# Uneven chunks, and one DRAM round trip for each chunk instead of each pair, in a recommender tower

### What is the reference?

```python
e = stack([tbl_f[ids[:, f]] for f in range(39)], axis=1)        # 512 x 39 x 16
z0 = einsum('bid,bjd->bdij', e, e).reshape(B, D, 39 * 39)
cur0 = relu(einsum('bdk,kl->bld', z0, W0))                      # l = 128
next_h, direct0 = split(cur0, 2, axis=1)                        # 64 and 64
z1 = einsum('bid,bjd->bdij', e, next_h).reshape(B, D, 39 * 64)
cur1 = relu(einsum('bdk,kl->bld', z1, W1))
z = sum(concatenate([direct0, cur1], axis=1), axis=-1)          # 192 a sample
h = concatenate([z, dense_ctx], axis=1)
y = relu(relu(h @ W_top1 + b_top1) @ W_top2 + b_top2) @ W_top3
```

### What does the change do?

The chunks become 18, fifteen times 32, and 14 samples, so there are 17. Three chunks are picked by matmuls, and gathered in 6, 11 and 11 indirect DMAs; the others in 10, and the last in 5. From the fourth chunk on each has a DRAM tensor of its own and is loaded alone, by five indirect DMAs; `x` has four places of one chunk where it had two of a pair. Five gathers of the chunk after next now go ahead of a load, where it was four. The first layer of the second chunk comes after five units of the first, that of the third before all units of the second; each of these picks is put just ahead of it. The warm-up has 11 matmuls, where it had 18. Instructions take only the columns of their chunk.

```diff
-SB = NC // D
-CH = B // SB
+SIZES = [18] + [32] * 15 + [14]
+CH = len(SIZES)
...
-GATHERS = 10
-PICKED = 4
-PICK_GATHERS = 11
+PICKED = 3
+GATHERS = [6, 11, 11] + [10] * 13 + [5]
...
-L0_AT = 3
-AHEAD = 4
+L0_AT = [5, 0] + [3] * (CH - 3)
+AHEAD = 5
-WARM_UP = 18
+WARM_UP = 11
-XS = 2
-PC = 2 * NC
+XS = 4
...
-LATE = B - SB
+LATE = FIRST[CH - 1]
...
-        x = sb("x", [P, XS, POS, PC])
+        x = sb("x", [P, XS, POS, NC])
...
-            def load_pair(m):
-                for c in (2 * m, 2 * m + 1):
-                    pool.wait_ge(x_stored[c % ES], stored_of(c))
-                pool.wait_ge(prod_ready, unit1(2 * (m - XS) + 1, U1 - 1) + 1)
+            def load_x(c):
+                pool.wait_ge(x_stored[c % ES], stored_of(c))
+                if c >= XS:
+                    pool.wait_ge(prod_ready, unit1(c - XS, U1 - 1) + 1)
                 for a in range(POS):
                     pool.indirect_dma_start(
-                        out=x[:, m % XS, a, :], out_offset=None, in_=x_pair[m][0:F, :],
+                        out=x_at(c)[:, a, :], out_offset=None, in_=x_rows[c][0:F, :],
...
-            for m in range(2, CH // 2):
-                load_pair(m)
-                for c in (2 * m + 2, 2 * m + 3):
-                    if c < CH:
-                        gather(c, AHEAD if c % 2 == 0 else 0, GATHERS)
-                if 2 * m + 4 < CH:
-                    gather(2 * m + 4, 0, AHEAD)
+            for c in range(PICKED, CH):
+                load_x(c)
+                if c + 1 < CH:
+                    gather(c + 1, AHEAD, GATHERS[c + 1])
+                if c + 2 < CH:
+                    gather(c + 2, 0, AHEAD)
...
-            pick(1)
             pe.wait_ge(w1_in, 16)
             for c in range(CH):
-                if 2 <= c + 1 < PICKED:
-                    pick(c + 1)
                 for k in range(U1):
-                    if k == L0_AT and c == 0:
-                        pe.wait_ge(x_ready[1], POS)
-                    if k == L0_AT and c + 1 < CH:
+                    if c + 1 < CH and k == L0_AT[c]:
+                        if c < 2:
+                            pick(c + 1)
+                            pe.wait_ge(x_ready[c + 1], POS)
                         for k0 in range(U0):
                             contract0(c + 1, k0)
                     contract1(c, k)
```

More of the change, by code:

```diff
@@ L19 @@
 NC = 512
-SB = NC // D
-CH = B // SB
+SIZES = [18] + [32] * 15 + [14]
+CH = len(SIZES)
+FIRST = [sum(SIZES[:c]) for c in range(CH)]
+WIDTHS = [D * size for size in SIZES]
 PARTS = 3
-GATHERS = 10
-PICKED = 4
-PICK_GATHERS = 11
-IDS = PICKED * PICK_GATHERS + (CH - PICKED) * GATHERS
+PICKED = 3
+GATHERS = [6, 11, 11] + [10] * 13 + [5]
+IDS = sum(GATHERS)
+IDS_AT = [sum(GATHERS[:c]) for c in range(CH)]
 TAIL_P = PARTS * F
 TAIL_F = 4
-TAIL_ROWS = GATHERS
+TAIL_ROWS = 10
 TAIL_END = TAIL_P + TAIL_ROWS
@@ L109, in tower @@
         b2_sb = sb("b2_sb", [P, M2])
-        e = sb("e", [P, ES, PICK_GATHERS * D])
-        x_pair = [None, None] + [nc.dram_tensor(f"x_pair{m}", [FR, PC], F32, kind="Internal").ap()
-                           for m in range(2, CH // 2)]
-        x = sb("x", [P, XS, POS, PC])
+        e = sb("e", [P, ES, max(GATHERS) * D])
+        x_rows = [nc.dram_tensor(f"x_rows{c}", [FR, WIDTHS[c]], F32, kind="Internal").ap()
+                  if c >= PICKED else None for c in range(CH)]
+        x = sb("x", [P, XS, POS, NC])
         h_direct = sb("h_direct", [P, 2, NC])
@@ L132, in tower @@
         x_ps = [h1_ps + [acc1[1]], [acc1[1], acc0[1]] + h1_ps[:3], h1_ps[3:] + h1_ps[:3] + h1_ps[3:]]
-        x_ps.append(x_ps[2])
         ids_in = sem("ids_in")
@@ L171, in unit0, with has_tail, loaded_of @@
         def unit0(c, k):
-            return k if c == 0 else U0 + (c - 1) * (U0 + U1) + L0_AT + k
+            return k if c == 0 else U0 + (c - 1) * (U0 + U1) + L0_AT[c - 1] + k
         def unit1(c, k):
-            return U0 + c * (U0 + U1) + k + (U0 if k >= L0_AT and c + 1 < CH else 0)
+            return U0 + c * (U0 + U1) + k + (U0 if c + 1 < CH and k >= L0_AT[c] else 0)
         def x_at(c):
[L178 to L182, removed]
+            return x[:, c % XS, :, 0:WIDTHS[c]]
+        def has_tail(c):
+            return PARTS * GATHERS[c] < SIZES[c]
         def gathered_of(c):
-            return 16 * sum(PICK_GATHERS if n < PICKED else GATHERS for n in range(c % ES, c + 1, ES))
+            return 16 * sum(GATHERS[c % ES:c + 1:ES])
         def stored_of(c):
-            return X_STORED * len([n for n in range(c % ES, c + 1, ES) if n >= PICKED])
-        def loaded_of(m):
-            return 16 * (m // XS)
+            return 16 * sum(PARTS + (2 if has_tail(n) else 0) for n in range(c % ES, c + 1, ES) if n >= PICKED)
+        def loaded_of(c):
+            return 16 * len([n for n in range(c % XS, c + 1, XS) if n >= PICKED])
         def spread_of(c):
             return H_IN * (c // 2 + c % 2)
-        X_STORED = 16 * (PARTS + 2)
         H_IN = 16 * 2
@@ L211, in _ @@
                 sp.wait_ge(gathered[c % ES], gathered_of(c))
-                rows = x_pair[c // 2][:, c % 2 * NC:(c % 2 + 1) * NC]
                 for r in range(PARTS):
[L214 to L218, removed]
+                    first = r * GATHERS[c] * D
+                    width = min(GATHERS[c] * D, WIDTHS[c] - first)
+                    sp.dma_start(x_rows[c][0:F, first:first + width],
+                                 e[r * F:(r + 1) * F, c % ES, 0:width]).then_inc(x_stored[c % ES], 16)
+                for n in range(2 if has_tail(c) else 0):
+                    first = (PARTS * GATHERS[c] + n) * D
                     at = n * TAIL_F * D
                     sp.dma_start(
-                        rows[:, first:first + D].rearrange("(j k) d -> j k d", k=TAIL_F),
+                        x_rows[c][:, first:first + D].rearrange("(j k) d -> j k d", k=TAIL_F),
                         e[TAIL_P:TAIL_END, c % ES, at:at + TAIL_F * D].rearrange("j (k d) -> j k d", d=D),
@@ L236, in gather @@
                 for k in range(first, end):
-                    at_k = ids_at(c) + k
+                    at_k = IDS_AT[c] + k
                     pool.indirect_dma_start(
@@ L241, in gather @@
                     ).then_inc(gathered[c % ES], 16)
-            def load_pair(m):
-                for c in (2 * m, 2 * m + 1):
-                    pool.wait_ge(x_stored[c % ES], stored_of(c))
-                pool.wait_ge(prod_ready, unit1(2 * (m - XS) + 1, U1 - 1) + 1)
+            def load_x(c):
+                pool.wait_ge(x_stored[c % ES], stored_of(c))
+                if c >= XS:
+                    pool.wait_ge(prod_ready, unit1(c - XS, U1 - 1) + 1)
                 for a in range(POS):
                     pool.indirect_dma_start(
-                        out=x[:, m % XS, a, :], out_offset=None, in_=x_pair[m][0:F, :],
+                        out=x_at(c)[:, a, :], out_offset=None, in_=x_rows[c][0:F, :],
                         in_offset=bass.IndirectOffsetOnAxis(ap=index_sb[:, a:a + 1], axis=0),
-                    ).then_inc(x_in[m % XS][a], 16)
+                    ).then_inc(x_in[c % XS][a], 16)
             pool.wait_ge(ids_in, 32)
-            for n, cols in enumerate((slice(0, PICK_GATHERS), slice(PICK_GATHERS, IDS))):
+            for n, cols in enumerate((slice(0, GATHERS[0]), slice(GATHERS[0], IDS))):
                 nc.gpsimd.tensor_tensor(rows_sb[:, cols], ids_sb[:, cols], starts_sb[:, cols],
@@ L258, in _ @@
                 if n == 0:
[L259 to L263, removed]
-            pool.wait_ge(index_in, 16)
-            gather(5, 0, GATHERS)
-            gather(6, 0, AHEAD)
-            for m in range(2, CH // 2):
-                load_pair(m)
-                for c in (2 * m + 2, 2 * m + 3):
-                    if c < CH:
-                        gather(c, AHEAD if c % 2 == 0 else 0, GATHERS)
-                if 2 * m + 4 < CH:
-                    gather(2 * m + 4, 0, AHEAD)
+                    gather(0, 0, GATHERS[0])
+            for c in range(1, PICKED + 1):
+                gather(c, 0, GATHERS[c])
+            gather(PICKED + 1, 0, AHEAD)
+            pool.wait_ge(index_in, 16)
+            for c in range(PICKED, CH):
[4 more added lines that the diff above has]
+                    gather(c + 2, 0, AHEAD)
         @block.tensor
@@ L283, in contract0 @@
                     t = 2 * k + n
-                    ins = nc.tensor.matmul(acc0[c % 2][:, :], w0_sum[:, t, :],
-                                           prod[:, u % RING, n, :],
+                    ins = nc.tensor.matmul(acc0[c % 2][:, 0:WIDTHS[c]], w0_sum[:, t, :],
+                                           prod[:, u % RING, n, 0:WIDTHS[c]],
                                            start=(t == 0), stop=(t == TILES0 - 1))
@@ L295, in contract1 @@
                     t = 2 * k + n
-                    ins = nc.tensor.matmul(acc1[c % 2][:, :], w1_sb[:, t, :], prod[:, u % RING, n, :],
```

(76 more changed lines are left out.)

### What did one profiled run look like?

One profiled execution on the slowest core, in us unless ns is written; L12 is line 12 of the kernel. 1 busy time (PEld: TensorE's weight loads), 2 busy tenths in 40 slices (PEclk: granted clock), 3 DMA queues, 4 the chain that ended last, 5 costly groups with the idle time before them and its releaser, 6 DMA issues.

```text
span 435.3 us, 3090 instructions
## 1 busy us (share of the span) xinstructions
PE 429.9 (99%) x1100; PEld 201.0 (46%) x1100; DVE 298.5 (69%) x280; ACT 40.9 (9%) x71; POOL 245.7 (56%) x200
## 2 busy tenths in 40 slices
PE   8989999999999999999999999999999999999997
PEld 3556455464444444444444444444444444444444
DVE  1246765758788778787887878787787787778210
ACT  1024012030000000000000000000000000000212
POOL 5787887888888878858885888488622000000000
PEclk9999999999999999999999999999999999999999
DMA  8400140412815381548235631666075505041000
GB/s 244 131 6 7 14 93 8 89 26 60 263 43 104 110 239 14 97 125 203 38 55 144 185 81 19 144 193 109 7 141 203 96 0 92 5 79 19 1 0 0
DMA packets 23841, 37.95 MB, mean 87 GB/s; under 512 B 6645, under 2 KB 11441, under 8 KB 23698
## 3 DMA queue, kind: packets, MB, share of 16 engines
q10 hardware_dynamic: 10320, 17.72, 20.1%
q0 software_dynamic: 9568, 17.08, 14.8%
q1 hardware_dynamic: 3938, 2.95, 2.4%
HBM read 21.05 MB, written 0.96 MB: 51 GB/s over the span
## 4 chain that ended last, share of the span: by engine, by line
PE 91%; POOL 5%; issue 2%; DMA 1%; ACT 0%; DVE 0%
PE acc L296 63%; PE acc L284 21%; POOL e L238 5%; PE h_ps L342 3%; PE acc L317 2%; PE h_ps L307 2%; DMA starts_sb<-table_starts 1%; DMA e<-table,rows_sb 1%; PE acc L326 0%; PE acc L342 0%; POOL rows_sb L255 0%; DVE zin_b L520 0%; ACT cur L434 0%; ACT h_sb L445 0%; ACT y_sb L448 0%
## 5 line engine op out<-in xcount | busy, mean ns | idle before, releaser
L296 PE MATMUL acc<-prod,w_sb 128*128 128x512 f32 x640 | 278.2, 592 | 0.0
L507 DVE TENSOR_TENSOR prod<-x,h 128x1024 f32<-128x1024 f32 x160 | 194.4, 1224 | 61.0 <-PE acc L296 28.9
L238 POOL DMA_INDIRECT e<-table,rows_sb x164 | 207.1, 1263 | 49.9 <-issue 48.8
L296 PEld LDWEIGHTS acc<-prod,w_sb 128*128 128x128 f32 x640 | 121.4, 190 | 151.9 <-issue 151.9
L284 PE MATMUL acc<-prod,w_sum 128*128 128x512 f32 x224 | 98.8, 592 | 0.4 <-DVE prod L488 0.4
L488 DVE TENSOR_TENSOR prod<-x 128x1024 f32<-128x1024 f32 x48 | 58.6, 1226 | 38.6 <-PE acc L296 18.8
L284 PEld LDWEIGHTS acc<-prod,w_sum 128*128 128x128 f32 x224 | 42.5, 190 | 53.7 <-issue 53.7
L248 POOL DMA_INDIRECT x<-x_pair,index_sb x30 | 37.6, 1252 | 30.5 <-DVE prod L507 14.4
L434 ACT ACTIVATE cur<-acc 128x512 f32<-128x512 f32 x16 | 9.6, 597 | 172.6 <-PE acc L296 172.6
L415 ACT ACTIVATE h_direct<-acc 128x512 f32<-128x512 f32 x16 | 9.6, 597 | 164.5 <-PE acc L284 164.5
L520 DVE TENSOR_REDUCE zin_b<-cur 128x32 f32<-128x512 f32 x16 | 10.9, 680 | 14.6 <-ACT cur L434 14.6
(11 more groups left out here) (26 smaller groups left out, 43.1 us busy)
## 6 DMA issues: line engine op xcount, KB each, us to landing
h<-h_direct ACTq DMA_DIRECT2D x60, 256.0 KB, 5.9
e<-table,rows_sb POOLq DMA_INDIRECT x164, 3.3
w_sb<-w SPq DMA_DIRECT2D x1, 1280.0 KB, 11.7
x_pair<-e SPq DMA_DIRECT2D x36, 24.4 KB
wt_sb<-wt ACTq DMA_DIRECT2D x1, 512.0 KB, 10.2
x<-x_pair,index_sb POOLq DMA_INDIRECT x30, 5.9
w_ij<-w0a ACTq DMA_DIRECT2D x1, 448.0 KB, 4.0
w_ji<-w0b ACTq DMA_DIRECT2D x1, 448.0 KB, 7.4
```

Of the source, the lines that this page charges most:

```text
L238: pool.indirect_dma_start(out=e[:, c % ES, k * D:(k + 1) * D], out_offset=None, in_=table, in_offset=bass.IndirectOffsetOnAxis(ap=rows_sb[ ...
L296: ins = nc.tensor.matmul(acc1[c % 2][:, :], w1_sb[:, t, :], prod[:, u % RING, n, :], start=(t == 0), stop=(t == TILES1 - 1))
L507: nc.vector.tensor_tensor(prod[:, u % RING, :, :], x_at(c)[:, a, :].unsqueeze(1).broadcast_to([P, 2, NC]), h[:, c % 2, 2 * q:2 * q + 2, :] ...
```

### How long did it take before?

| what | value |
|---|---|
| median of the runs | 437.0 us |
| profiled execution | 437.16 us |
| its span in the profile | 435.3 us |
| TensorE matmuls busy | 429.9 us (99%), 1100 |
| VectorE busy | 298.5 us (69%), 280 |
| GpSimd busy | 245.7 us (56%), 200 |
| ScalarE busy | 40.9 us (9%), 71 |
| chain that ended last, by engine | TensorE 91%, GpSimd 5%, issue 2%, DMA 1% |
| mean granted TensorE clock | 0.999 |

### What was predicted before the run?

TensorE bounded the kernel before, GpSimd's indirect DMAs after: about 11 us saved gives 426 us, GpSimd's rate gives 10 to 12 us back (about 437), and a small part of the store waits makes 440 us, range 427 to 456.

### Did it help?

Run time went up by 1.1%.

The kernel after takes 442.5 us (median of four runs, 440.13 to 446.97) against 437.04 us before: 1.0106 times the time, 95% interval 1.007 to 1.0142. That is a little slower, and inside two per cent. The profiled execution took 440.13 us, with a span of 438.5 us against 435.3 us. The runs after differ by several us, where those before agreed within 0.2 us apart from one outlier.

The account below looks back on a forecast made before the run.

Parts of the forecast that it names:

- 14 us given back: Chunks 4 to 15 and loads: 10 to 12 us from GpSimd's rate, plus a small part of 5 to 9 us from store waits.
- The gain at the front: Start of the kernel, with the last chunk's tail: together about 11 us shorter, 426 us if nothing else came to limit.
- a first pick 6.0 us earlier: TensorE's warm-up: 14 fewer matmuls at 0.43 us bring the first pick forward 6.0 us; five fewer gathers allow it.
- The eight spreading matmuls: First chunk on TensorE: they shrink from 512 to 288 columns, saving about 1.5 us.
- The smaller last chunk's tail: End of the kernel: the smaller last chunk returns about 1 us.
- GpSimd's rate as the new limit: Each chunk: 15 indirect DMAs at 1.65 us take 24.7 us, more than TensorE's 23.17; alone about 437 us.
- the lead: GpSimd ahead of TensorE: some 3 us, used up after two or three chunks, then about 1.2 us lost a chunk.
- The wait of a load for its chunk's store: Loads of x: a store 11.55 us late against 9.9 us covered; some 5 to 9 us, a small part taken.
- The rival by which each store would arrive 11.5 us late: Stores meeting the spreading of h: chunks of about 26.3 us, some 455 us; slower by over 2% had chance 0.37.

### Why the time came out a little above before

**The main cause.** Loading each chunk alone gives GpSimd 10 gathers and 5 loads for every chunk, where it had 25 indirect DMAs for two. Fifteen take 24.4 us, measured over six chunks in which GpSimd waited for nothing; TensorE needs a chunk every 23.17 us. For seven chunks a lead covered the difference; then TensorE waited before each of six chunks and lost 10.4 us. With loads that read rows stored long before, so that none waited for a store, 7.9 of the 10.4 us stayed. With VectorE's product columns halved, the same indirect DMAs became shorter, a chunk's fifteen took 21.4 us, and the loss was nil, although loads waited 16.6 us for stores; the kernel took 429.9 us. With every second load of the later chunks left out, and so the old count of instructions, the loss was nil too and the time 431.1 us; with one gather more a chunk it was 37.2 us and the time 470.1 us. The forecast of 440 us had named this cause: a start some 11 us shorter, which alone would give 426 us, and 14 us given back, most of them because GpSimd cannot keep up.

**The gain at the front was forecast as 11 us and measured 7.2.** Without the 10.4 us the span would be 438.5 - 10.4 = 428.1 us against 435.3 before, and the run with half of the loads had 428.0. The term that was mis-sized most is the first: a first pick 6.0 us earlier, by the length of seven fewer warm-up matmuls of the source (14 records). It came 4.05 us earlier, at 16.02 instead of 20.07 us, because the warm-up now ended first and the last of the six gathers, issued at 10.19 us, was still to land. The windows of the kernel after, at the start (start and end in us, length; busy us of PE, PEld, DVE, ACT and POOL, with instructions; granted clock, 1.00 being full; DMA share, GB/s):

```profile
11.00:16.00 5.00, 2.46 (x6) 0.77 (x5) 3.03 (x5) 0.00 (x0) 4.10 (x5) 1.00 0.83 260
16.00:21.40 5.40, 5.25 (x31) 5.13 (x31) 0.96 (x2) 1.80 (x5) 3.88 (x6) 0.68 0.08 6
```

From 11 to 16 us the DMA engines were busy 0.83 of the time, with weights in the main. The trace of before already had such a late landing: its sixth gather and the time from that gather's issue to its landing are

```profile
10.24 0.94 POOL L238 DMA_INDIRECT e<-table,rows_sb  x1 [0.30 <-issue]
DMA to landing us min/median/max: 5.5/5.5/5.5
```

which is about 15.7 us, while its last gather of the first chunk, issued at 17.03 us when the DMA engines were nearly idle (0.09 busy from 16 to 20 us), took 2.5 us. The forecast counted the issue of the gathers and not their landing. That the busy DMA engines are the reason is likely, but not tested. After 2.57 us of idling TensorE's granted clock was 0.68 on average over the first pick, which means that it spent part of it at the lower of its two levels; its thirty records of 96 columns took 5.2 us, more than the thirty wider ones of before (4.5 us). The eight spreading matmuls became 1.5 us shorter, as forecast (2.18 us for 3.67). The smaller last chunk's tail, put at 1 us, returned nothing: from the first layer of the last chunk to the end of the span are 43.9 us, and 56.8 before, of which the 18 samples fewer make 13.0.

**GpSimd's rate as the new limit was right, and so was its size:** 24.7 us a chunk was worked out from the slots of before; 24.4 came while GpSimd waited for nothing, and 24.9 over all twelve chunks, waits included. By the forecast's own figures that is 24.7 - 23.18 = 1.5 us a chunk too slow, but it went on with 1.2 us, which is what 24.4 makes; with 1.5, twelve chunks and 3 us of lead its sum would have been some 15 us and not 10 to 12. What failed was the lead, which had no working. The forecast let 3 us of it be used up after two or three chunks and then counted 1.2 us a chunk. The lead was some 10 us (from a chunk's first load to its first matmul are 18.5 us at chunk 3, and 7.9 when TensorE waited). That single loads land 3.9 us after issue and not 5.9, and that TensorE came 3.8 us later than forecast, would account for most of the difference. It lasted until chunk 9, and its last 3 us went when the load of chunk 10 waited 3.11 us for its store. The six chunks behind it then cost 1.7 us each, 10.4 in all. That this is a loss inside the forecast's 10 to 12 us is luck: six chunks at 1.7 us came to about the same as nine at 1.2. So is the closeness of the whole: the start gave 3.8 us less than forecast, and the loss was 3.6 us smaller than the 14 us that the forecast gave back.

**That a wait of TensorE costs more than its length was not foreseen.** Before chunk 12 it waited 2.39 us, and the 14 first-layer matmuls behind took 7.88 us instead of 6.25. Windows of the kernel after, in the same columns, the chunk before that stretch and the chunk that begins with it:

```profile
270.55:296.35 25.80, 23.41 (x55) 10.18 (x55) 18.06 (x18) 1.19 (x2) 19.13 (x17) 1.00 0.45 100
296.35:322.53 26.18, 25.05 (x54) 10.81 (x55) 18.13 (x18) 1.19 (x2) 19.79 (x16) 0.94 0.46 98
```

The granted clock fell from 1.00 to 0.94 over that chunk, which is the extra 1.6 us. The six waits add up to 7.4 us, the lower clock to 1.6, and about 0.2 us at each restart make up the rest of the 10.4.

**The wait of a load for its chunk's store, taken as a small extra, was about that.** With loads that read rows stored long before, no load waited, and the time was 439.5 us (1.0019 times before, against 1.0106 after the change), with 7.9 us still lost: the wait is worth some 2.5 to 4 us, by the loss in the two profiled executions or by the ratios of the runs. The rival by which each store would arrive 11.5 us late and the time reach 455 us did not come: after the change four loads of fourteen waited for their stores, 7.9 us in all. Those four started 11.3 to 12.3 us after the last gather of their chunk, as late as the rival has it, but the others did not wait. The forecast's working was loose in both: half of 1.65 us, by which a store of 11.55 us outlasts the 9.9 us that the five gathers ahead cover, makes 9.9 us in twelve chunks and not 5 to 9; and chunks of 26.3 us, twelve of them less 3 us of lead, make some 460 us and not 455.

**Why fifteen indirect DMAs take 24.4 us.** One takes 0.94 us where VectorE is idle and often 1.4 to 2.0 us beside its products. In the timeline of the kernel after, VectorE idles from 288.8 to 295.0 us:

```profile
291.17 0.95 POOL L245 DMA_INDIRECT x<-x_rows,index_sb  x1 [0.30 <-issue]
292.43 0.94 POOL L245 DMA_INDIRECT x<-x_rows,index_sb  x1 [0.30 <-issue]
...
294.93 0.94 POOL L235 DMA_INDIRECT e<-table,rows_sb  x1 [0.30 <-issue]
294.98 3.50 DVE L480 TENSOR_TENSOR prod<-x 128x1024 f32<-128x1024 f32 x3 [6.17 <-DMA x<-x_rows,index_sb]
296.18 1.98 POOL L235 DMA_INDIRECT e<-table,rows_sb  x1 [0.30 <-issue]
```

The two loads beside an idle VectorE took 0.95 and 0.94 us, the second gather beside its products 1.98; the first, begun 0.05 us ahead of them, still took 0.94. With half of the product columns left out, the gathers fell from a mean of 1.295 to 1.115 us, the loads from 1.192 to 1.079, and the kernel took 429.9 us. So VectorE's work lengthens GpSimd's slots here, and VectorE's work per chunk is given. The Trainium skill's page "SBUF — State Buffer", section "SBUF: two separate sides", says that DMAs of GpSimd's queue have their descriptors written by GpSimd, and that a VectorE operation in a two-port mode locks it out of a shared port pair meanwhile. By its part "Who interferes with whom" the products here are not of that kind: an operation with two SBUF inputs contends only with a GpSimd operation that reads SBUF, and `tensor_tensor` was not seen to stall DMAs. Here such products do lengthen indirect DMAs, as the rows and the halved columns show, and the measurement decides; whether it is the port pair, or something else that VectorE does, no run here shows.

### What carries over to other kernels?

Where an engine off the critical path issues work chunk by chunk, multiply its mean slot, as measured beside the other engines' work, by the slots of one chunk, and compare that with the pace of the engine that limits: 15 x 1.63 = 24.4 us against 23.17 was enough to turn a start worth 7.2 us into a net loss, though GpSimd was busy only 67% of the span. Count the lead as well, from the start of the load to its use and less what the load needs to land, because the loss is the drift beyond it. A split that halves the size of a transfer doubles its instructions, and on an engine whose cost is per instruction it pays only as long as that engine has slots to spare.

### What did the runs show of the hardware?

- At best an indirect DMA costs GpSimd the same for rows of 64 B, 2 KB and 4 KB, 0.94 us and 0.30 us to the next, in gathers, in single loads and in the pair loads of before.
- Waits of TensorE of about the same length were not followed by the same clock: with loads that did not wait for their store, 14 matmuls took 6.25 us behind a wait of 2.31 us and 7.94 behind one of 2.24. The waits of about 1 us after the change were all followed by 6.25.
- The time varied more where GpSimd and the DMA engines set the pace: ten runs with loads that did not wait for their store lay between 435.0 and 443.6 us, four with VectorE's columns halved, in which TensorE set it, between 429.3 and 430.8.
